# A gated cross-attention block on one core: first moments spread by TensorE, another order of the first loads, splits and drains, and the first stack loaded in the last pair but one

### Which function is being tuned?

```python
def attention(query, key, value, Wq, bq, Wk, bk, Wv, bv, Wo, bo):
    Q, K, V = query @ Wq + bq, key @ Wk + bk, value @ Wv + bv      # 1024, 256 and 256 columns
    ...                                                            # heads: 8 x 4 for Q, 8 for K and V
    w = softmax(einsum('bhgqd,bhkd->bhgqk', Q, K) / sqrt(32))
    y = einsum('bhgqk,bhkd->bhgqd', w, V)
    return y.transpose(0, 3, 1, 2, 4).reshape(B, S, 1024) @ Wo + bo

def feed_forward(x, weight, bias, lora_A, lora_B, starts):
    y = einsum('bsd,od->bso', x, weight) + bias
    seg = searchsorted(starts, arange(B), side='right') - 1
    ...                                                            # A, Bw: the adapter of each sequence
    lo = einsum('bsr,bor->bso', einsum('bsd,brd->bsr', x, A), Bw)
    return y + where(seg > 0, lo, 0)

x = x + tanh(g_xattn) * attention(layernorm(x), ctx, ctx, ...)     # x, ctx: (32, 128, 1024) float32
x = x + tanh(g_ffn) * feed_forward(layernorm(x), ...)
```

### Which lines change?

- The moments of the first pair no longer go through memory. VectorE multiplies an identity matrix by the mean, and by the inverse deviation, of each token (`diagonals`), and TensorE multiplies a matrix of ones by the two diagonals, ahead of the third and the fourth projection group; VectorE centres and scales from PSUM. The loops for later pairs still go through memory, with their semaphore counts one lower.
- The loads of the adapters' starts and of the query bias are issued later.
- For the first pair ScalarE makes the high halves of the key and value weights without a stop, then the drains of the two key groups, and the splits of the query weights around those of x. VectorE and ScalarE do these steps ahead of the loop over groups, and the two drains come ahead of further work. VectorE splits pieces 12 and 14 two groups later.
- The stack and the values of the first sequence are loaded at the end of the last pair but one, where they were loaded behind the projection stage.
- In the last attention step VectorE makes the low halves of the first four pieces of the linear layer's weights, of which GpSimd made two.

```diff
--- before.py
+++ after.py
@@ -140,6 +140,8 @@
         self.x2T = [x2T_even, self.atT]
         self.k_stack = [home(f"k_stack{i}", [P, 4, 2, P], F32R, (40 + 4 * i) * KB) for i in range(2)]
         self.k_out = [home(f"k_out_{t}", [P, 2, 2, P], F32R, (44 + 2 * i) * KB) for i, t in enumerate(("hi", "lo"))]
+        self.ones = home("ones", [P, P], F32, 40 * KB)
+        self.diagonals = [home(f"diagonals{i}", [P, 2, P], F32, (41 + i) * KB) for i in range(2)]
         self.raw_x = [home(f"raw_x{i}", [P, EMBED], F32, (48 + 4 * i) * KB) for i in range(2)]
         self.x1 = [home(f"x1_{i}", [P, EMBED], F32, (40 + 4 * i) * KB) for i in range(4)]
         self.bo_row = home("bo_row", [P, EMBED], F32, 56 * KB)
@@ -175,6 +177,7 @@
         self.p_ps = bank[4:8]
         self.score_ps, self.turn_ps, self.at_ps, self.o_ps = bank[0:2], bank[2:4], bank[4], bank[5:7]
         self.f_ps, self.u_ps = bank[0:2], [bank[4], bank[7]]
+        self.spread_ps = bank[0:2]
 
         self.moments_dram = nc.dram_tensor("moments_d", (BATCHES, P, 2), F32).ap()
         self.q_dram = nc.dram_tensor("queries", (PAIRS, 2, P, 2, EMBED), F32).ap()
@@ -194,6 +197,7 @@
         self.w_loaded = [sem(f"w_loaded{i}") for i in range(16)]
         self.w_hi, self.w_lo = sem("w_hi"), [sem("w_lo_by_dve"), sem("w_lo_by_pool")]
         self.moments_stored, self.moments_loaded = two("moments_stored"), two("moments_loaded")
+        self.ones_ready, self.diagonals_ready, self.spread = sem("ones_ready"), sem("diagonals_ready"), sem("spread")
         self.c_hi, self.c_lo, self.x_hi, self.x_lo = (sem(n) for n in ("c_hi", "c_lo", "x_hi", "x_lo"))
         self.projected, self.p_hi, self.drained = sem("projected"), sem("p_hi"), sem("drained")
         self.q_stored, self.k_stored, self.v_stored = two("q_stored"), sem("k_stored"), sem("v_stored")
@@ -274,6 +278,11 @@
         body(Step(n))
 
 
+def wf_low(sems, w):
+
+    return (sems[1], w // 2 - 1) if w in (5, 7) else (sems[0], w + 1 if w < 4 else w // 2 + 3)
+
+
 LAST = Step(PAIRS - 1)
 ALL_GROUPS = PAIRS * PAIR_GROUPS
 KEYS_AND_VALUES_DONE = ALL_GROUPS - PAIR_GROUPS + FIRST_Q
@@ -331,10 +340,8 @@
         if not i.within(PAIRS):
             return
 
-        if i.const() and i.n == 1:
-            sp.wait_ge(g.xn_ready, b + 1)
         src = m.moments_dram[i.n * 2 + b]
-        need(sp, g.moments_stored[b], i.n * DMA + DMA)
+        need(sp, g.moments_stored[b], i.n * DMA)
         sp.dma_start(m.moments[b][:, :, :], src.partition_broadcast(P)).then_inc(
             g.moments_loaded[b], DMA)
 
@@ -400,6 +407,10 @@
                     store_moments(i + 2, b)
                 for b in range(2):
                     spread_moments(i + 2, b)
+        if i.at(PAIRS - 2) and s == 11:
+            load_q_stack(Step(0))
+            load_k_stack(Step(0))
+            load_values(Step(0))
 
     def load_q_stack(b):
         if not b.within(BATCHES):
@@ -511,7 +522,6 @@
         store_out(i + (-1))
         load_x1(i + 3)
 
-    sp.dma_start(m.starts_i[:, :], args["starts"].partition_broadcast(P)).then_inc(g.starts_loaded, DMA)
     load_c(Step(0), 0)
     load_w(0)
     load_c(Step(0), 1)
@@ -523,15 +533,18 @@
         load_w(w)
     for b in range(2):
         load_xt(Step(0), b)
-    sp.dma_start(m.bq_col[:, :], args["bq"].rearrange("(c p) -> p c", p=P),
-                 allow_slow_non_contiguous=True).then_inc(g.bq_loaded, DMA)
     sp.dma_start(m.bk_col[:, :], args["bk"].rearrange("(h p) -> p h", p=P),
                  allow_slow_non_contiguous=True).then_inc(g.bk_loaded, DMA)
     sp.dma_start(m.bv_row[:, :], args["bv"].partition_broadcast(P)).then_inc(g.bv_loaded, DMA)
-    for w in range(8, 16):
+    for w in range(8, 12):
+        load_w(w)
+    sp.dma_start(m.bq_col[:, :], args["bq"].rearrange("(c p) -> p c", p=P),
+                 allow_slow_non_contiguous=True).then_inc(g.bq_loaded, DMA)
+    for w in range(12, 16):
         load_w(w)
     for b in range(2):
         load_x_nat(Step(1), b)
+    sp.dma_start(m.starts_i[:, :], args["starts"].partition_broadcast(P)).then_inc(g.starts_loaded, DMA)
     for dst, src in ((m.gates[:, 0:1], args["g_xattn"]), (m.gates[:, 1:2], args["g_ffn"])):
         sp.dma_start(dst, src.partition_broadcast(P)).then_inc(g.gates_loaded, DMA)
     sp.dma_start(m.bo_row[:, :], args["bo"].partition_broadcast(P)).then_inc(g.bo_loaded, DMA)
@@ -540,9 +553,6 @@
     for b in range(2):
         spread_moments(Step(1), b)
     projection_loop(sp, projection)
-    load_q_stack(Step(0))
-    load_k_stack(Step(0))
-    load_values(Step(0))
     attention_loop(sp, attention)
     feed_forward_loop(sp, feed_forward)
     for i in range(2):
@@ -693,7 +703,7 @@
         for r in range(GROUP_MM):
             k, term = divmod(r, TERMS)
             if b.at(0) and r % (2 * TERMS) == 0:
-                pe.wait_ge(*by_turns(g.wf_lo, 4 * h + k // 2))
+                pe.wait_ge(*wf_low(g.wf_lo, 4 * h + k // 2))
             nc.tensor.matmul(m.f_ps[h][:, :], x2T[term // 2][:, k, :], m.wfs[h][term % 2][:, k, :],
                              start=(r == 0), stop=False)
         if b.at(0):
@@ -710,8 +720,20 @@
         turn_x2(i + 1)
         feed(i, 1)
 
+    def spread_moments(b):
+        if b == 0:
+            pe.wait_ge(g.ones_ready, 1)
+        pe.wait_ge(g.diagonals_ready, 2 * b + 2)
+        nc.tensor.matmul(m.spread_ps[b][:, 0:2 * P], m.ones[:, :], m.diagonals[b][:, :, :].rearrange("p s t -> p (s t)"),
+                         start=True, stop=True).then_inc(g.spread, 1)
+
+    def projection(i, s):
+        if i.at(0) and s in (2, 3):
+            spread_moments(s - 2)
+        project(i, s, 0, GROUP_MM)
+
     pe.wait_ge(g.ident_ready, 1)
-    projection_loop(pe, lambda i, s: project(i, s, 0, GROUP_MM))
+    projection_loop(pe, projection)
     attention_loop(pe, attention)
     feed_forward_loop(pe, feed_forward)
 
@@ -766,23 +788,13 @@
             out, bias = m.q_ring[slot][0][:, :, kv % 2, :], m.bq_col[:, kv:kv + 1]
         nc.scalar.activation(out, ps, ACT.Identity, bias=bias).then_inc(g.p_hi, 1)
 
-    def store_moments(i, b):
-        act.wait_ge(g.rstd_ready, b + 1)
-        act.dma_start(m.moments_dram[b], m.mean_var[b][:, :]).then_inc(g.moments_stored[b], DMA)
-
-    def spread_moments(i, b):
-        act.wait_ge(g.moments_stored[b], DMA)
-        act.dma_start(m.moments[b][:, :, :], m.moments_dram[b].partition_broadcast(P)).then_inc(g.moments_loaded[b], DMA)
-
     def projection(i, s):
         if s == 0:
             drain_high(i + (-1), PAIR_GROUPS - 1)
-            x_high(i, 0)
-            x_high(i, 1)
-            if i.at(0):
-                for w in range(12, 16):
-                    split_w(w)
-        else:
+            if not i.at(0):
+                x_high(i, 0)
+                x_high(i, 1)
+        elif not (i.at(0) and s <= 2):
             drain_high(i, s - 1)
         if s == 6:
             context_high(i + 1, 0)
@@ -858,17 +870,15 @@
 
     context_high(Step(0), 0)
     context_high(Step(0), 1)
-    for w in range(4):
+    for w in range(8):
         split_w(w)
-    for b in range(2):
-        store_moments(Step(0), b)
-    for w in range(4, 6):
-        split_w(w)
-    for b in range(2):
-        spread_moments(Step(0), b)
-    for w in range(6, 8):
-        split_w(w)
-    for w in range(8, 12):
+    drain_high(Step(0), 0)
+    drain_high(Step(0), 1)
+    split_w(8)
+    x_high(Step(0), 0)
+    split_w(9)
+    x_high(Step(0), 1)
+    for w in range(10, 16):
         split_w(w)
     projection_loop(act, projection)
     act.wait_ge(g.gates_loaded, 2 * DMA)
@@ -933,7 +943,7 @@
     def before_variance(i, b):
         if i.within(PAIRS):
             need(dve, g.stats_ready, i.n * 4 + 2 * b + 2)
-            need(dve, g.moments_stored[b], i.n * DMA)
+            need(dve, g.moments_stored[b], i.n * DMA - DMA)
 
     def variance(i, b):
         if not i.within(PAIRS):
@@ -946,9 +956,13 @@
         if not i.within(PAIRS):
             return
         need(dve, g.xt_loaded[b], i.n * DMA + DMA)
-        need(dve, g.moments_loaded[b], i.n * DMA + DMA)
+        if i.at(0):
+            dve.wait_ge(g.spread, b + 1)
+        else:
+            need(dve, g.moments_loaded[b], i.n * DMA)
         t = m.raw_x[b][:, :].rearrange("p (k t) -> p k t", k=KC)
-        mean = m.moments[b][:, :, 0].unsqueeze(1).broadcast_to([P, KC, P])
+        mean = m.spread_ps[b][:, 0:P] if i.at(0) else m.moments[b][:, :, 0]
+        mean = mean.unsqueeze(1).broadcast_to([P, KC, P])
         nc.vector.tensor_tensor(t, t, mean, ALU.subtract).then_inc(g.x_centred, 1)
 
     def scale(i, b):
@@ -956,21 +970,21 @@
             return
         need(dve, g.x_centred, i.n * 2 + b + 1)
         t = m.raw_x[b][:, :].rearrange("p (k t) -> p k t", k=KC)
-        rstd = m.moments[b][:, :, 1].unsqueeze(1).broadcast_to([P, KC, P])
+        rstd = m.spread_ps[b][:, P:2 * P] if i.at(0) else m.moments[b][:, :, 1]
+        rstd = rstd.unsqueeze(1).broadcast_to([P, KC, P])
```

(36 more changed lines are left out.)

### What did one profiled run look like?

How to read it: one execution, slowest core, us unless ns; L and a number is a source line. 1 busy time by engine, 2 the same in 40 slices (tenths; PEclk the granted TensorE clock), 3 DMA queues, 4 the chain that set the end, 5 groups by cost and what they waited for, 6 DMA issues and landing times.

```text
span 1736.5 us, 33865 instructions
## 1 busy us (share of the span) xinstructions
PE 1685.5 (97%) x11136; PEld 1429.5 (82%) x11136; DVE 942.5 (54%) x1893; ACT 710.7 (41%) x2627; POOL 510.7 (29%) x409
## 2 busy tenths in 40 slices
PE   3999999999999799999999999999999999999999
PEld 3999999999999777777777777777677777777776
DVE  4754444444543366666666666666654444444442
ACT  3222222222222477777777777777721111111110
POOL 3322112211221355555555555555510000000000
PEclk8899999999999899999999999999999999999999
DMA  7565566556554955566665555566522222222220
GB/s 263 182 218 161 173 200 191 168 169 209 180 169 134 264 148 146 155 157 157 156 163 155 145 145 145 156 156 157 185 96 72 73 72 72 72 73 72 72 73 37
DMA packets 156068, 251.34 MB, mean 145 GB/s; under 512 B 18465, under 2 KB 106657, under 8 KB 156034
## 3 DMA queue, kind: packets, MB, share of 16 engines
q1 hardware_dynamic: 155458, 250.63, 49.3%
q10 hardware_dynamic: 576, 0.26, 0.1%
HBM read 171.13 MB, written 79.72 MB: 144 GB/s over the span
## 4 chain that ended last, share of the span: by engine, by line
PE 94%; DVE 2%; DMA 2%; ACT 1%; issue 0%; SPq 0%; POOL 0%; ACTq 0%; DVEq 0%
PE bank L575 31%; PE bank L697 21%; PE bank L634 21%; PE bank L599 7%; PE bank L588 6%; PE bank L615 4%; PE bank L668 2%; PE bank L681 2%; PE bank L704 2%; PE bank L703 1%; DMA k_stack<-keys 1%; DMA moments_d<-mean_var 0%; DMA moments<-moments_d 0%; DVE wide_lo L883 0%; DMA cT_raw<-in_ctx 0%
## 5 line engine op out<-in xcount | busy, mean ns | idle before, releaser
L800 ACT ACTIVATE probs<-bank,neg_max 128x128 f32<-128x128 f32 x1024 | 362.8, 366 | 195.1 <-DVE neg_max L1026 194.8
L1249 POOL TENSOR_TENSOR probs<-probs,inv_sum 128x512 f32<-128x512 f32 x256 | 268.7, 1050 | 351.0 <-DVE inv_sum L1032 351.0
L575 PE MATMUL bank<-xT_hi,wide_hi 128*128 128x256 f32 x1024 | 292.6, 286 | 13.2 <-DVE k_out_lo L923 13.2
L575 PE MATMUL bank<-xT_hi,wide_lo 128*128 128x256 f32 x1024 | 291.3, 285 | 0.0
L575 PE MATMUL bank<-xT_lo,wide_hi 128*128 128x256 f32 x1024 | 291.3, 284 | 0.0
L1023 DVE TENSOR_REDUCE row_max<-bank 128x4 f32<-128x512 f32 x256 | 175.9, 687 | 106.1 <-PE bank L588 105.9
L575 PEld LDWEIGHTS bank<-xT_hi,wide_hi 128*128 128x128 f32 x1024 | 198.3, 194 | 13.4 <-DVE k_out_lo L923 13.4
L800 ACT ACTIVATION_READ_ACCUMULATOR probs<-bank,neg_max 128x1 f32 x1024 | 207.7, 203 | 0.0
L767 ACT ACTIVATE q_ring_hi<-bank,bq_col 128x256 fp32r<-128x256 f32 x128 | 60.7, 475 | 337.4 <-PE bank L575 332.8
L575 PEld LDWEIGHTS bank<-xT_hi,wide_lo 128*128 128x128 f32 x1024 | 198.3, 194 | 0.0
L575 PEld LDWEIGHTS bank<-xT_lo,wide_hi 128*128 128x128 f32 x1024 | 198.2, 194 | 0.0
(11 more groups left out here) (122 smaller groups left out, 3616.1 us busy)
## 6 DMA issues: line engine op xcount, KB each, us to landing
q_stack<-queries SPq DMA_DIRECT2D x96, 512.0 KB, 6.9
cT_raw<-in_ctx SPq DMA_DIRECT2D x32, 512.0 KB, 6.4
x_nat<-in_x SPq DMA_DIRECT2D x32, 512.0 KB, 6.6
raw_x<-in_x_t SPq DMA_DIRECT2D x32, 512.0 KB, 6.9
queries<-q_ring_hi SPq DMA_DIRECT2D x64, 256.0 KB, 2.6
queries<-q_ring_lo SPq DMA_DIRECT2D x64, 256.0 KB, 2.9
raw_x<-in_x SPq DMA_DIRECT2D x32, 512.0 KB, 8.7
attended<-x_out SPq DMA_DIRECT2D x32, 512.0 KB, 8.0
```

What stands on the lines that cost most here:

```text
L575: mm = nc.tensor.matmul(out, weights, data, start=(r == 0), stop=(r == GROUP_MM - 1))
L800: ins = nc.scalar.activation(m.probs[s % 4][:, j, :], m.score_ps[s % 2][:, j * P:(j + 1) * P], ACT.Exp, bias=m.neg_max[:, s, j:j + 1], sca ...
L1249: nc.gpsimd.tensor_tensor(m.probs[s % 4][:, :, :], m.probs[s % 4][:, :, :], m.inv_sum[:, s, :].unsqueeze(2).broadcast_to([P, GROUPS, P]), ...
```

### How fast was the old version?

| | |
|---|---|
| median of 3 runs | 1739.46 us (1739.11 to 1740.52) |
| profiled execution | 1738.25 us |
| its span in the profile | 1736.5 us |
| PE busy | 1685.5 us, 97% |
| DVE busy | 942.5 us, 54% |
| ACT busy | 710.7 us, 41% |
| POOL busy | 510.7 us, 29% |

### What happened to the run time?

Faster: a run takes 0.88% less time than it did.

The changed kernel takes 1723.58 us (median of 4 runs, 1722.03 to 1725.82) against 1739.28 us for the kernel before on the same chip (4 runs). The ratio is 0.9912, with a 95% interval of 0.9895 to 0.9929. The profiled execution took 1722.75 us, its span is 1721.0 us.

The account below looks back on a forecast made before the run. The prediction took TensorE, busy for 97% of the span, to set the end. Savings of 14.4 + 11 + 2 = 27.4 us in its waits gave 1739.5 - 27.4 = 1712 us, range 1705 to 1721 us.

Parts of the forecast that it names:

- 14.4 us at the start: Fifth projection group: spreading the moments by a matmul replaces 15.2 us of transfers; it begins near 33 us, saving 14.4 us.
- 11 us at the first attention unit: First attention unit: with the stack loaded a pair earlier, 9.0 us of wait and about 2 us of low clock go.
- 2 us in the last attention step: Last attention unit: GpSimd's splits ahead of its divisions go, so TensorE's 4.4 us wait shrinks; 2 us taken, VectorE's extra splits considered.
- nothing would be given back: Behind the start: later waits of this size don't exist and middle pairs keep their work, so no gain is lost.
- The low clock: Behind the start's idle time: the low clock probably stays, since an idle stretch of about 5 us remains.

### Why the forecast of 1712 us was 12 us too low

The direction was right and the time was not: 1723.6 us against a range of 1705 to 1721. The forecast added three gains, 14.4 us at the start, 11 us at the first attention unit and 2 us in the last attention step, 27.4 us in all, and held that nothing would be given back. Two of its steps failed. That nothing would give the gain back was wrong by 6.7 us, since the second pair's work held up the drains of the first pair once that ran earlier. And the third gain of 2 us was a loss of 5.4 us, since VectorE's splits waited in its queue for ScalarE. The traces show 16.6 us won at the start, 6.7 given back behind it, 11.1 won at the stack and 5.4 lost in the last attention step: 16.6 - 6.7 + 11.1 - 5.4 = 15.6 us, where the measured times are 15.7 us apart. That the total still came within 12 us of the forecast owes 2.2 us to a start that won more than was taken.

**The start: the mechanism was right and the size 2.2 us low.** The forecast put the fifth projection group (the first group of queries; a group is 24 matmuls) at 33 us, by counting nine operations of VectorE, 9.4 us, behind the first two groups, and 2 us for operations that run slower. It began at 30.75 us, 16.6 us earlier than before. VectorE's row of these operations began at 21.2 us, as forecast, but took only 9.6 us to the first drain's end: one pair of them ran slower, by 0.8 us, and TensorE needed only the first of the two drains. With the moments sent through memory again and all the rest kept, the group began at 42.1 us and the kernel took 1733.3 us. So the matmul gives 11.3 us of the 16.6, and 5.3 us come from the new order of the queues; the forecast gave the whole to the transfers. The kernel before made the statistics of the second pair, 3.3 us of VectorE from 41.3 us on, ahead of the first pair's last splits and drain, and the change puts them behind. The wait of 5.3 us for the value weights, which went away as well, was not what set this group: with the moments through memory it was gone, and TensorE's next wait only grew from 13.2 to 15.0 us. A store of 1 KB took 7.1 to 7.6 us while the DMA engines were loaded to 95% and more, and 3.63 us at 37 us, when they had little to do. The Trainium skill, page "DMA: Bandwidth & Descriptors", section "Anatomy of one DMA — SWDGE (gpsimd) path", gives about 2.0 us of fixed cost for a transfer issued by GpSimd. No run here shows that way; these rows, of transfers issued by ScalarE and the sync engine, lie above it.

**"Nothing should give the gain back": this step failed.** It was argued from the list of TensorE's waits before, which had none of that size behind 47 us but the one for the stack. But such a list shows only what binds at the old pace. The fifth group came 16.6 us earlier and the second pair's work only about 8: VectorE's statistics of it began at 33.6 us where it was 41.3, the sync engine issued the load of its x at 41.6 us where it was 49.8, and VectorE centred it from 47.92 us where it was 56.4. So that centring stood 9.0 us behind the fifth group before, and 17.2 us now. Part of this lag is the change's own doing, since its new order puts the second pair's statistics behind the first pair's drains; what the old place would have given was not tried. TensorE was ready for the ninth group at 46.4 us and waited 3.2 us, for a drain that stood behind this centring in VectorE's queue. Another 1.6 us went to the low clock behind that wait, and 1.7 us to one split that wasn't ready and the low clock behind the gap ahead of the fifth group. Four traces with the same work up to there gave back 6.4 to 7.6 us. With only the load of x moved ahead a wait of 2.9 us stayed, now behind the moments and then behind the context (4.6 us given back, 1724.5 us). With x and context loaded early and the centring moved behind two more drains, 2.1 us were given back where it was 6.4, and the kernel took 1712.8 us; without these edits it had taken 1715.4 us on another chip. So the cause is work for the next pair that stands ahead of a drain in an in-order queue and waits for a transfer. Whether earlier loads alone, of x and of the context, would do was not tried.

**The first attention unit: right.** The forecast took 9.0 us of wait and about 2 us of low clock; the traces show 11.1 us. With the load put back behind the loop the kernel took 1736.5 us, 12.9 us more, and its trace lost 12.2 of them at the first scores.

**The last attention step: the sign was wrong.** The forecast held that GpSimd's splits delay its divisions, and took 2 us for their removal, with the two more splits on VectorE set against it without a row for their place. What they cost was their place: VectorE came to each split before ScalarE had made the high half, which stood behind the exponentials of the unit, and the next unit's maxima stood behind the split. So exponentials 1.24 us, high half 0.96, low half 1.23, maxima 0.61 and 0.18 ran one after the other, VectorE waited 7.4 us for high halves, and TensorE's waits for divisions and transposed probabilities rose from 4.2 to 8.7 us in the step. With two splits given back to GpSimd the kernel took 1717.9 us, and nothing was lost in the step. With all four on VectorE but one unit later it took 1715.4 us; VectorE's waits fell to 0.4 us, and the step gained 1.1 us on the kernel before. So the cost of the four was their in-order wait and not their work, and of the 2 us that were hoped for 1.1 can be had.

**The low clock.** The forecast left it in place behind the start, and that held. The granted clock averaged 0.61 of full speed from 36 to 40 us and 0.54 from 50 to 53 us, after gaps of 3.6 and 3.2 us. The lower level is 1.2 GHz of 2.4. The Trainium skill, page "TensorE: Matmul & The Clock Gate", section "Part 1: The HAM clock gate (the "warmup" mystery)", names these two levels, and says that the number of slow matmuls differs from run to run for one kernel. The traces agree: behind the same gap of 3.6 us the low stretch lasted 6.8 us in the changed kernel and 3.4 us with two splits given back to GpSimd, an edit that touches nothing near the start. Such differences, 1 to 3 us of the span, are why single stages were compared here beside the times.

Open: an earlier store of the queries (it lands at 57 us) and the second pair's statistics ahead of the first pair's drains were not tried.

### What carries over to other kernels?

A list of waits tells what binds at today's pace. When a start is to become 15 us faster, look for the next iteration's statistics and transfers, ask whether they come as much earlier, and which drains stand behind their consumers in the same queue. An operation that is moved to another engine needs a place in that queue at which its input is ready: the same four splits cost 5.4 us at one place and won 1.1 us one unit later. Look at such waits together, since with the load of x moved alone the next transfer held the queue nearly as long.

### What did the runs show of the hardware?

A store of 1 KB took 3.6 us from its issue to its landing with the DMA engines nearly idle and 7.6 us with them loaded. VectorE's centring took 1.21 us with its second operand in PSUM, and 1.23 us with it in SBUF. The matmul of ones by the diagonals in plain float32, 256 columns wide, shows in the trace as two matmul instructions for each sequence, of 0.38 us each. Four traces with the same work up to the second pair stood 8.5 to 9.9 us ahead of the kernel before when it began, with low stretches of 3.4 or 6.8 us behind the same gaps. The four products that make the diagonals took 0.28 to 1.32 us each for 128 x 128 elements, in a stretch in which GpSimd was busy beside VectorE.
